# Cross-attention in banks: row turn and outputs move from the maxima's ring into the scores' banks

### Which function is being tuned?

```python
def _L0_xattn_ref(q, k, v, attention_mask, Wq, bq, Wk, bk, Wv, bv, Wo, bo):   # 16 heads of 32
    qm = _split_heads(q @ Wq.T + bq)          # q: 512 latents
    km = _split_heads(k @ Wk.T + bk)          # k = v: context of 8192 rows
    vm = _split_heads(v @ Wv.T + bv)
    scores = jnp.einsum('bnlh,bnph->bnlp', qm, km) / np.sqrt(HEAD_DIM).astype(np.float32)
    scores = jnp.where(mask, scores, MASK_FILL)
    attn = jax.nn.softmax(scores, axis=-1)
    out = jnp.einsum('bnlp,bnph->bnlh', attn, vm)
    ...
x = x + _L0_xattn_ref(_layernorm(x, axis=-1), ctx_1024, ctx_1024, mask_BxS2_bf1, ...)
x = x + _L0_attn_ref(_layernorm(x, axis=-1), ...)
x = x + _L0_ffn_ref(_layernorm(x, axis=-1), ...)
```

### Which lines change?

Turn and outputs leave the ring and take a slot each in the rotation of the three score banks. The ring then holds only the fours of maxima, which come behind every fourth score tile (after the values that are due there) instead of at 16 of 18 places spread over the 64 tiles. The turn stands ahead of the values due at tile 56 (before: at tile 53, behind them), the outputs at tile 10 (before: tile 7). ScalarE copies the row into `q` instead of VectorE. GpSimd adds the two halves of its sums, so the outputs have one reduction to do instead of two in each quarter. The first head's turn moves behind the last of the values. The loads of `q`, of the second head's leading operands and of the first keys move behind the third context block's turn in the loop, and VectorE waits for the masks' `bias` at the first maximum instead of ahead of the loop.

```diff
-    EVENTS, OUT_AT, TURN_AT = QUADS + 2, 2, 15
-    BEGUN = EVENTS - 1 - TURN_AT
+    BEFORE, BEHIND = 0, 1
+    MAXIMA_AT = [(4 * i + 1, BEHIND) for i in range(QUADS)]
+    TURN_AT, OUT_AT = (56, BEFORE), (10, BEFORE)
+    BEGUN = sum(at > TURN_AT for at in MAXIMA_AT)
...
+    slots = [("turn", 0, 0)]
+    for n in range(XH):
+        for tile in range(TILES):
+            slots.append(("score", n, tile))
+            for place in (BEFORE, BEHIND):
+                if (tile, place) == OUT_AT and n > 0:
+                    slots.append(("out", n - 1, 0))
+                if (tile, place) == TURN_AT and n + 1 < XH:
+                    slots.append(("turn", n + 1, 0))
+    slots.append(("out", XH - 1, 0))
...
+        def slot_free(index):
+
+            kind, n, tile = slots[index]
+            return (s["p"], n * TILES + tile + 1) if kind == "score" else (s["row"] if kind == "turn" else s["given"], n + 1)
...
-            load_q(0)
-            load_q(1)
-            load_leading(1)
-            sp.dma_start(words(m["k"][3 * XD + 1:ROWS_K, 0]), scr["ones"][:, 0:QLEN]).then_inc(s["rows0"], 16)
-            load_k(0)
             for j in range(VT):
                 if j + 2 < VT:
                     sp.wait_ge(s["lo"], j + 1)
                     sp.dma_start(raw[:, j % 2], ins["ctx"][j + 2]).then_inc(raw_in[j % 2], 16)
+                if j == 2:
+                    load_q(0)
+                    load_q(1)
+                    load_leading(1)
+                    sp.dma_start(words(m["k"][3 * XD + 1:ROWS_K, 0]), scr["ones"][:, 0:QLEN]).then_inc(s["rows0"], 16)
+                    load_k(0)
...
+            def slot_bank(kind, n, tile=0):
+                index = slot_of[kind, n, tile]
+                if index >= SBANKS:
+                    pe.wait_ge(*slot_free(index - SBANKS))
+                return g["ps"][:, SCORES + index % SBANKS, :]
+
+            def turn(n):
+                pe.wait_ge(s["maxed"], n + 1)
+                out = slot_bank("turn", n)
...
+            def outputs(n):
+                pe.wait_ge(s["out_read"], n + 1)
+                pe.wait_ge(s["sum_pool"], DONE_POOL[n + 1])
...
+                out = slot_bank("out", n)
+                parts = [m["sums"][:, n % 2, 0:BANK]] + ([late_sums[:, 0:BANK], late_sums[:, BANK:2 * BANK]] if n == XH - 1 else [])
...
             pe.wait_ge(s["vout"], VT * NC4)
+            turn(0)
             for n in range(XH):
                 for tile in range(TILES):
                     scores(n, tile)
-                    due(n, tile)
-                    for event in events(n, tile):
-                        through_ring(event)
+                    for place in (BEFORE, BEHIND):
+                        if place == BEHIND:
+                            due(n, tile)
+                        for head, idx in maxima(n, (tile, place)):
+                            leading(head, idx)
+                        if (tile, place) == OUT_AT and n > 0:
+                            outputs(n - 1)
+                        if (tile, place) == TURN_AT and n + 1 < XH:
+                            turn(n + 1)
...
+            def take_row(n):
+                act.wait_ge(s["turned"], n + 1)
+                bank = SCORES + slot_of["turn", n, 0] % SBANKS
+                nc.scalar.copy(m["q"][3 * XD:ROWS_K, n % 2, :], g["ps"][3 * XD:ROWS_K, bank, :]).then_inc(s["row"], 1)
...
+                    if tile == TURN_AT[0] and n + 1 < XH:
+                        take_row(n + 1)
...
+                pool.wait_ge(s["sum_pool"], DONE_POOL[n + 1] - 1)
+                nc.gpsimd.tensor_tensor(mine[:, 0:BANK], mine[:, 0:BANK], mine[:, BANK:2 * BANK], ALU.add).then_inc(s["sum_pool"], 1)
...
-            dve.wait_ge(s["bias"], 16 * WIDE)
             for j in range(VT):
                 if j + 1 < VT:
                     split_lo(j + 1)
                 for t in range(NC4):
-                    for event in beside(j, t):
-                        from_ring(event)
+                    for head, idx in beside(j, t):
+                        if head == 0 and idx == 0:
+                            dve.wait_ge(s["bias"], 16 * WIDE)
+                        look(head, idx)
```

More of the change, by code:

```diff
@@ L359, in cross_attention @@
     on_pool = [others if n < XH - 1 else others[0::2] for n in range(XH)]
-    POOL_OPS = [len(on) - 1 for on in on_pool]
+    POOL_OPS = [len(on) for on in on_pool]
     DONE_POOL = [sum(POOL_OPS[:n]) for n in range(XH + 1)]
@@ L365, in cross_attention, with maxima @@
     LEAD, SPARE = 6, 4
[L367 to L379, removed]
+    def maxima(n, at):
+        if at not in MAXIMA_AT:
+            return []
+        count = QUADS + n * QUADS + BEGUN + MAXIMA_AT.index(at)
+        return [divmod(count, QUADS)] if count < XH * QUADS else []
+    before = [divmod(i, QUADS) for i in range(QUADS + BEGUN)]
     def beside(j, t):
@@ L384, in beside @@
         return before[done[0]:done[1]]
-    after = [("out", XH - 1, 0)]
-    order = before + [e for n in range(XH) for tile in range(TILES) for e in events(n, tile)] + after
-    entry_of = {e: i for i, e in enumerate(order)}
+    slots = [("turn", 0, 0)]
[8 more added lines that the diff above has]
+    slots.append(("out", XH - 1, 0))
+    slot_of = {slot: i for i, slot in enumerate(slots)}
     k_view = scr["k"].rearrange("s (q t) (h r) c -> s q h r t c", q=QUARTERS, h=XH)
@@ L392, in cross_attention @@
     with ExitStack() as ctx:
-        s = semaphores_again(nc, ctx, "xa", "early ones rows0 rows bias scored p sum_pool sum_dve pv ring_in ring_out topped maxed row out_read inv "
+        s = semaphores_again(nc, ctx, "xa", "early ones rows0 rows bias scored p sum_pool sum_dve pv found looked topped maxed turned row folded given out_read inv "
                              "in0 in1 hi lo vprod vout vs0 vs1 q0 q1 qm0 qm1 km0 km1 v00 v01 v10 v11 k0 k1 k2 k3 k4")
@@ L475, in _ @@
                 if n + 2 < XH:
-                    sp.wait_ge(s["ring_in"], entry_of["max", n, QUADS - 1] + 1)
+                    sp.wait_ge(s["found"], (n + 1) * QUADS)
                     load_leading(n + 2)
@@ L493, in _ @@
         def _(pe):
[L494 to L529, removed]
@@ new lines, in leading @@
+            def leading(n, idx):
+                c, qb = idx // QB, idx % QB
+                if idx == 0:
+                    pe.wait_ge(qm_in[n % 2], n // 2 * 64 + 64)
+                    pe.wait_ge(km_in[n % 2], n // 2 * 64 + 64)
+                if n * QUADS + idx > 0:
+                    pe.wait_ge(s["looked"], n * QUADS + idx)
+                for r in range(4):
+                    rows = slice(r * XD, (r + 1) * XD)
+                    last = nc.tensor.matmul(g["ps"][:, R + r, :], m["qm"][rows, n % 2, qb * P:(qb + 1) * P], m["km"][rows, n % 2, c, :],
+                                            start=True, stop=True)
+                last.then_inc(s["found"], 1)
@@ new lines, in slot_bank @@
+            def slot_bank(kind, n, tile=0):
[6 more added lines that the diff above has]
+                out = slot_bank("turn", n)
+                for qb in range(QB):
+                    last = nc.tensor.matmul(out[3 * XD:ROWS_K, qb * P:(qb + 1) * P], m["row"][:, qb, :], g["ident"][:], start=True, stop=True)
+                last.then_inc(s["turned"], 1)
@@ new lines, in outputs @@
+            def outputs(n):
+                pe.wait_ge(s["out_read"], n + 1)
+                pe.wait_ge(s["sum_pool"], DONE_POOL[n + 1])
+                if n == XH - 1:
+                    pe.wait_ge(s["sum_dve"], len(on_vector) - 1)
+                out = slot_bank("out", n)
+                parts = [m["sums"][:, n % 2, 0:BANK]] + ([late_sums[:, 0:BANK], late_sums[:, BANK:2 * BANK]] if n == XH - 1 else [])
+                for qb in range(QB):
+                    at = slice(qb * P, (qb + 1) * P)
+                    nc.tensor.matmul(out[:, qb * P:qb * P + XD + 1], m["o"][:, at], g["fold"][:], start=True, stop=False)
+                    for i, part in enumerate(parts):
+                        last = nc.tensor.matmul(out[:, qb * P + XD:qb * P + XD + 1], part[:, at], m["ones"][:, 0:1],
+                                                start=False, stop=(i == len(parts) - 1))
+                last.then_inc(s["folded"], 1)
@@ L531, in scores @@
             def scores(n, tile):
-                count = n * TILES + tile
                 quarter, keys = key_columns(n, tile)
@@ L542, in scores @@
                     pe.wait_ge(k_in[quarter % KRING], quarter // KRING * 64 + 64)
-                if count >= SBANKS:
-                    pe.wait_ge(s["p"], count - SBANKS + 1)
-                nc.tensor.matmul(g["ps"][:, SCORES + count % SBANKS, :], keys, m["q"][0:ROWS_K, n % 2, :], start=True, stop=True
+                nc.tensor.matmul(slot_bank("score", n, tile), keys, m["q"][0:ROWS_K, n % 2, :], start=True, stop=True
                                  ).then_inc(s["scored"], 1)
@@ L597, in _ @@
                     scores(n, tile)
-                    due(n, tile)
```

(62 more changed lines are left out.)

### What does the profiler show before the change?

One profiled execution on the slowest core, in us unless ns is written; L12 is line 12 of the kernel. 1 busy time (PEld: TensorE's weight loads), 2 busy tenths in 40 slices (PEclk: granted clock), 3 DMA queues, 4 the chain that ended last, 5 costly groups with the idle time before them and its releaser, 6 DMA issues. The chain is left out here.

```text
span 2027.5 us, 24908 instructions; the slowest of 8 cores (1991.2 to 2027.5 us)
## 1 busy us (share of the span) xinstructions
PE 1822.1 (90%) x9398; PEld 1056.4 (52%) x9398; DVE 1209.4 (60%) x1318; ACT 983.5 (49%) x1549; POOL 815.7 (40%) x382
## 2 busy tenths in 40 slices
PE   4999689999999999999999999999797997289999
PEld 2887567774333333333333333333585766168887
DVE  3676423435667666666766666762545863767776
ACT  2333223235556555656655656657233542056665
POOL 0000000005778877878877777885003640000000
PEclk8999778889999999999999999999798997589999
DMA  5799884457543345444344454330253321339995
GB/s 174 226 291 282 251 213 142 159 156 177 116 98 82 79 103 110 98 98 87 82 107 99 101 111 89 80 97 1 99 192 110 109 78 46 141 117 336 332 333 200
DMA packets 171100, 294.18 MB, mean 145 GB/s; under 512 B 14114, under 2 KB 92578, under 8 KB 157602
## 3 DMA queue, kind: packets, MB, share of 16 engines
q1 hardware_dynamic: 170980, 292.58, 51.7%
HBM read 231.37 MB, written 61.16 MB: 144 GB/s over the span
## 5 line engine op out<-in xcount | busy, mean ns | idle before, releaser
L671 DVE CUSTOM_DVE_ANT_0 ps<-ps,xa_bias 128x2048 f32<-128x2048 f32 x256 | 588.7, 2300 | 312.5 <-PE ps L515 312.5
L658 POOL TENSOR_TENSOR xa_sums<-xa_p,xa_sums 128x1024 f32<-128x1024 f32 x294 | 698.3, 2375 | 142.1 <-ACT xa_p L639 118.7
L639 ACT ACTIVATE xa_p<-ps 128x512 f32<-128x512 f32 x1024 | 557.9, 597 | 375.4 <-PE ps L545 375.2
L545 PE MATMUL ps<-xa_q,xa_k 98*128 98x512 f32 x1024 | 395.3, 465 | 1.0 <-ACT xa_p L626 0.7
L561 PE MATMUL ps<-xa_p,xa_v 128*32 128x512 f32 x2048 | 388.0, 629 | 0.0
L563 PE MATMUL ps<-xa_p,xa_ones 128*32 128x512 f32 x704 | 383.5, 628 | 0.0
L545 PEld LDWEIGHTS ps<-xa_q,xa_k 98*128 98x128 f32 x1024 | 172.4, 195 | 303.3 <-ACT xa_p L639 230.3
L658 POOL TENSOR_TENSOR xa_sums<-xa_p 128x1024 f32<-128x1024 f32 x16 | 37.6, 2350 | 540.2 <-ACT xa_p L639 540.2
L515 PE MATMUL ps<-xa_km,xa_qm 32*128 32x512 f32 x1024 | 133.7, 511 | 48.6 <-DVE xa_mx L671 39.3
L582 PE MATMUL ps<-w_wv_hi,xa_k 128*128 128x512 f32 x512 | 146.7, 435 | 27.1 <-DVE xa_k L692 27.1
L1464 DVE TENSOR_TENSOR ex_w_lo<-m_parts,ex_w_hi 128x2048 fp32r<-128x2048 f32 x64 | 146.0, 2282 | 2.2 <-ACT ex_w_hi L1437 2.2
(11 more groups left out here) (201 smaller groups left out, 2311.9 us busy)
## 6 DMA issues: line engine op xcount, KB each, us to landing
m_parts<-in_w_gate_up SPq DMA_DIRECT2D x64, 1024.0 KB, 6.8
xa_k<-scr_k SPq DMA_DIRECT2D x192, 256.0 KB
c_raw<-in_ctx SPq DMA_DIRECT2D x32, 1024.0 KB, 10.1
xa_km<-scr_k SPq DMA_DIRECT2D x64, 256.0 KB, 5.7
scr_v<-xa_p SPq DMA_DIRECT2D x16, 1024.0 KB, 5.7
xa_v<-scr_v SPq DMA_DIRECT2D x32, 512.0 KB, 8.9
scr_k<-proj_khi SPq DMA_DIRECT2D x15, 1024.0 KB, 10.6
scr_k<-proj_klo SPq DMA_DIRECT2D x15, 1024.0 KB, 14.9
```

The source lines that it names most:

```text
L545: nc.tensor.matmul(g["ps"][:, SCORES + count % SBANKS, :], keys, m["q"][0:ROWS_K, n % 2, :], start=True, stop=True).then_inc(s["scored"], 1)
L639: nc.scalar.activation(m["p"][:, pair % RING, tile % 2 * BANK:(tile % 2 + 1) * BANK], g["ps"][:, SCORES + count % SBANKS, :], ACT.Exp, sca ...
L658: nc.gpsimd.tensor_tensor(mine, m["p"][:, pair % RING, :], mine if i > 1 else m["p"][:, (n * PAIRS + on_pool[n][0]) % RING, :], ALU.add).t ...
L671: nc.vector.tensor_tensor_reduce(out=products, in0=products, in1=m["bias"][:, c].rearrange("p r x -> p (r x)"), scale=1.0, scalar=-3.0e38, ...
```

### What were the times without the change?

| What | Value |
|---|---|
| time, median of 3 runs | 2017.05 us (2012.83 to 2017.28) |
| profiled execution: time, span of the slowest core | 2029.25 us, 2027.5 us |
| spans of the cores | 1991.2 to 2027.5 us |
| granted clock, means of the cores | 0.923 to 0.943 |
| busy TensorE, VectorE, ScalarE, GpSimd | 90%, 60%, 49%, 40% |
| scores, 1024 tiles | first at 469.9 us, last at 1416.5 us |
| TensorE busy from 470 to 1420 us | 897.13 us of 950 |
| VectorE, ScalarE, GpSimd busy there | 599.36, 566.92, 735.93 us |
| granted clock there | 0.96 |

### Did it help?

Run time stayed within half a per cent, down by 0.32%.

The changed kernel takes 2010.53 us (median of 7 runs) against 2016.39 us (median of 7 runs) of the kernel before; the ratio is 0.9968, with a 95% interval of 0.9955 to 0.9981. So it is faster by some 6 us, 0.3%. The profiled execution took 2010.53 us, and its cores' spans are 1993.2 to 2008.8 us (before: 1991.2 to 2027.5).

A forecast was written before the change was run, and what follows sets the result against it. The prediction took TensorE to bound the heads, busy for 897 of 950 us. Its terms, -39 - 14 - 13 + 34 + 2 + 2, gave -28 us, so 1989 us, with a range of 1955 to 2024.

The forecast's parts named there:

- The waits of the fours of maxima for VectorE go: In the heads: with a four every fourth tile VectorE keeps up, so nearly all 39.3 us of TensorE's waits go, -39 us.
- The outputs' halved reductions: In the outputs: each quarter loses half of its four reducing matmuls, about 0.22 us, times 64, -14 us.
- The values' start without the wait for the mask's bias: At the start of the values: loads moved and VectorE's 18.38 us wait for `bias` gone, -13 us.
- first turn moved behind the values: At the first head's turn, now behind the last values: about +2 us.
- The new wait ahead of the turn: Between a head's last four and its turn: TensorE waits about 2.3 us in each of 15 heads, +34 us.
- The clock: In the heads: shorter outputs may spare some clock falls, the new wait may cause others; counted as +2 us.
- strongest case for the other side: At the new wait: clock falls in 15 heads, 3.4 us each, 51 us more, ending at 2040 us; slower had chance 0.14.

### Why was the prediction wrong?

The prediction said 28 us faster; it was 6. The main cause of the small gain is that the turn of the row maxima was put too close behind the last four of its head: TensorE waits there for VectorE, 35.6 us in 15 heads, and behind that idle time its clock falls to half for some 3.4 us or more (called a fall below). With the turn alone moved four tiles later, the wait and all falls behind turns went, and the kernel took 0.9636 of the time before, some 1943 us.

- **The waits of the fours of maxima for VectorE go (forecast -39).** Right: 39.3 us became 2.7 with a four for every fourth tile, 36.6 less.
- **The outputs' halved reductions (forecast -14).** Right: an output holds TensorE for 1.71 us instead of 2.67, which is 15 us over 16 heads. GpSimd's extra addition delayed nothing that the trace shows.
- **The values' start without the wait for the mask's bias (forecast -13, and +2 for the first turn moved behind the values).** Right: the stage takes 191.3 instead of 205.3 us, medians of the cores, and the gain is 12 us without two cores of the kernel before that ran it at a granted clock of 0.83 to 0.84. No run took this part alone.
- **The new wait ahead of the turn (forecast +34).** Right in place and size: 35.6 us, 15 times. TensorE has three score matmuls between the last four and the turn, 0.9 us. They can't cover the 3.2 us that VectorE takes from the last four to the row.
- **The clock (forecast +2). This is the step that failed.** The prediction saw that the new wait might let the clock fall, but let that cancel against falls spared by shorter outputs. Instead a fall, mostly of some 3.4 us, followed 14 of 15 turns on the profiled core, and falls behind outputs went from 11 to 14 of 15. The heads grew by 10.7 us though the three other terms there come to 35.6 - 36.6 - 15 = -16, so by this estimate the clock cost about 27 us instead of 2. The granted clock bears the size out: 0.92 instead of 0.96 over 920 us is 37 us at most. So does a run that filled the wait with eight more score matmuls, and so left the turn as late as it was: no falls behind turns, and heads 31 us shorter.

The prediction's strongest case for the other side, a fall in each of 15 heads at 3.4 us of lost time, had the right mechanism. It was too dear, since a fall behind a turn mostly lasts some 3.4 us at half speed and so loses half of that; and in the sum the whole of the clock was put at +2.

The Trainium skill, in "TensorE: Matmul & The Clock Gate", section "HAM oscillation — how this bites in real kernels", describes this pattern: a wait between groups of matmuls that is repeated every round lets the clock be throttled again, so that each round starts slow. The trace agrees: a granted clock of 0.99 up to the turn and 0.52 in the 3.5 us behind it, with a fall behind 14 of 15 turns. The waits of that section are for a DMA and last some 3 to 5 us; here waits for VectorE of 2.4 us in the mean went with it.

What stays open is whether the idle time alone lets the clock fall or only with the thin turn behind it, and why the falls behind outputs became more frequent in the changed kernel (14 of 15) and rarer with the turn four tiles later (6 of 15), while the output itself takes the same 1.7 us in both.

### What carries over to other kernels?

When work is taken out of a ring and placed by hand, count what the engine has to do between producer and consumer: here VectorE's chain needs 3.2 us and three score matmuls fill 0.9. Look at a repeated idle time of TensorE twice, as idle time and as the slow stretch that can follow it: here 35.6 us of waits came with some 27 us more through the clock. A later place in the program was the cheap cure: the heads took 54 us less with the turn one tile later and 78 less with it four tiles later. Matmuls that only filled the gap won back 31 us, about the clock's part.

### What did the runs show of the hardware?

TensorE got through the heads sooner by doing more: with 120 matmuls added in the waits they became 31 us shorter. The values behind the turn ran at 0.63 us instead of 1.07, and the falls behind outputs went from 14 to 10 of 15. Idle times of 2.4 us in the mean ahead of the turn went with a stretch at half clock behind 14 of 15 turns, idle times of 1.05 us in the mean with none. An output, 1.7 us of small matmuls without a wait, had such a stretch behind it in 14 of 15 heads of the changed kernel and in 6 of 15 with the turn four tiles later.
